# A gated cross-attention layer with experts on one core: the shared MLP two chunks behind, tokens and experts in one block, and a new place for one maximum

## The edit

Two things change. In the attention, VectorE's hand-written order within a step puts the maximum of head 8 and the spread of the first eight maxima ahead of the second low keys (`k_low(t + 2, 1)`), which stood ahead of both. In the token stage the shared MLP runs two chunks behind the router instead of one, over ten steps written out without a loop, with a third buffer for the transposed h; tokens and experts become one block, with the banks of PSUM, the hidden tiles and two semaphores in common. SyncE now waits for the scatters' count itself ahead of expert 0's rows, and stores the last two chunks of x + MLP behind the row loads of experts 0 and 1. The attention's weights and context buffers are given back before the later stages are laid out.

The diff, cut to its core:

```diff
@@ VectorE, attention step
                     if x:
                         maximum(t + 1, 7)
                         minus_max(t + 1, 0)
-                    if p:
-                        k_low(t + 2, 1)
-                    if x:
-                        spread_max(t + 1, 0)
                     if clips:
                         clip(t, 3)
                     if x:
                         maximum(t + 1, 8)
+                        spread_max(t + 1, 0)
+                    if p:
+                        k_low(t + 2, 1)
+                    if x:
                         maximum(t + 1, 9)
@@ tokens
-        hT = pair("h_T", [128, KH, CN])
+    hT = [sb(f"h_T{s}", [128, KH, CN]) for s in range(3)]
-            for c in range(2):
-                step(c, c % 2, True, c > 0)
-            with eng.Fori(1, NC // 2 - 1) as it:
-                for s in range(2):
-                    step(it * 2 + s, s, True, True)
-            for c in range(NC - 2, NC + 1):
-                step(c, c % 2, c < NC, True)
+        for c in range(NC + 2):
+            step(c, 0 <= c < NC, 0 <= c - 1 < NC, 0 <= c - 2 < NC)
@@ tokens, SyncE
-                for c in range(NC):
-
-                    sp.wait_ge(added, 2 * c + 2)
-                    sp.dma_start(out[c * CB:(c + 1) * CB, :, :].rearrange("b t d -> t b d"),
-                                 m.x[:, c * CB:(c + 1) * CB, :]).then_inc(m.base_stored, 16)
+        for c in range(NC - 2):
+            store_base(sp, m, out, c)
@@ tokens, VectorE
+        def step(c, lead, route, mlp):
+            s = c % 2
+            if route:
+                below_max(c - 1)
+            if mlp:
+                hidden(c - 2, s, 0)
+            if lead:
+                statistics(c, s)
+            elif route:
+                choose(c - 1)
+                place(c - 1, 1 - s)
+            if mlp:
+                hidden(c - 2, s, 1)
+            if lead:
+                normalise(c, s)
+            if mlp:
+                hidden(c - 2, s, 2)
+                if c > 2:
+                    add(c - 3, 1)
+            if lead and route:
+                choose(c - 1)
+            if lead:
+                base(c, s)
+            if mlp:
+                add(c - 2, 0)
+            if lead and route:
+                place(c - 1, 1 - s)
@@ tokens, TensorE
+        def step(c, lead, route, mlp):
+            s = c % 2
+            if mlp:
+                for f in range(NF):
+                    gate_up(c - 2, s, f)
+                    if route and not lead and f == 1:
+                        positions(c - 1)
+                if c > 2:
+                    down(c - 3, 1 - s, 1)
+            if lead:
+                transposes(c, s)
+            if mlp:
+                down(c - 2, s, 0)
+            if lead:
+                if route:
+                    positions(c - 1)
+                logits(c, s)
@@ experts, SyncE
+            if isinstance(e, int) and e == 0:
+                sp.wait_ge(m.rows_scattered, 16 * 2 * B)
+            if isinstance(e, int) and e == 2:
+                for c in range(NC - 2, NC):
+                    store_base(sp, m, out, c)
@@ build
+        of_tokens, of_experts = tokens(nc, ctx, ins, m, out), experts(nc, ctx, ins, m, out)
+        with nc.Block() as block:
+
+            @block.sync
+            def _(sp):
+                of_tokens[0](sp)
+                of_experts[0](sp)
...
```

More of the change, by code:

```diff
@@ new lines, in sb, with pair, sem @@
+    def sb(name, shape, dt=F32):
+        return ctx.enter_context(nc.sbuf_tensor(name, shape, dt))
+    def pair(name, shape, dt=F32):
+        return [sb(f"{name}{s}", shape, dt) for s in range(2)]
+    def sem(name):
+        return ctx.enter_context(nc.semaphore(name))
+    w = m.expert_w
+    rows = pair("rows", [RN, RT, D + 2])
+    at_f = pair("output_row", [RN, RT], U32)
+    weight = pair("row_weight", [RN, RT])
+    out_rows = out.rearrange("b t d -> (b t) d")
+    xT = pair("rows_T", [128, KH, CAP])
@@ new lines, in experts, with over_experts, new, on_sync @@
+    down_done, y_done = sem("expert_down_done"), [sem(f"y_done{i}") for i in range(2)]
+    def over_experts(eng, step):
+        for e in range(4):
+            step(e, e % 2, e // 2)
+        with eng.Fori(2, E // 2 - 1) as it:
+            for s in range(2):
+                step(it * 2 + s, s, it)
+        for e in range(E - 2, E):
+            step(e, e % 2, e // 2)
+    def new(e):
+        return isinstance(e, int) and e < 2
+    def on_sync(sp):
+        def load(e, s, use):
+            if isinstance(e, int) and e == 0:
[3 more added lines that the diff above has]
+                    store_base(sp, m, out, c)
+            if not new(e):
+                sp.wait_ge(numbered, e - 1)
+                sp.wait_ge(t_done, 2 * e - 2)
+            sp.dma_start(rows[s][:, :, :],
+                         m.xg[bass.ds(e * CAP, CAP), :].rearrange("(p t) d -> p t d", t=RT)
+                         ).then_inc(rows_loaded[s], 16)
+            if not new(e):
+                sp.wait_ge(gu_done, NF * e - NF)
+                load_expert_gate_up(sp, ins, m, e, s)
+                sp.wait_ge(down_done, 2 * e - 2)
+                load_expert_down(sp, ins, m, e, s)
+        over_experts(sp, load)
@@ new lines, in on_scalar, with take, silu, step @@
+    def on_scalar(act):
+        def take(e, s):
+            for k in range(KH):
+                act.wait_ge(t_done, 2 * e + k + 1)
+                if not new(e):
+                    act.wait_ge(gu_done, NF * e - NF)
+                nc.scalar.activation(xT[s][:, k, :], tp[k][:, 0:CAP], ACT.Copy).then_inc(t_emptied, 1)
+        def silu(e, s, f):
+            n = NF * e + f
+            q = (f + s) % 2
+            act.wait_ge(gu_done, n + 1)
+            if not (isinstance(e, int) and n < 2):
+                act.wait_ge(hid_done, n - 1)
+            nc.scalar.activation(sg[q][0:FN[f], :], gp[q][0:FN[f], 0:CAP], ACT.Silu).then_inc(silu_done, 1)
+        def step(e, s, use):
+            silu(e, s, 0)
+            silu(e, s, 1)
+            if not (isinstance(e, int) and e == E - 1):
+                take(e + 1, 1 - s)
+            silu(e, s, 2)
+        take(0, 0)
+        over_experts(act, step)
@@ L1771, in build @@
+    return on_sync, on_vector, on_gpsimd, on_tensor, on_scalar
 def build(nc, ins, out):
```

985 lines of the change are left out of this document (445 added, 540 removed).

## The computation

```
L = einsum('bqhd,bkhd->bhqk', q, k) / 16 ;  A = softmax(clip(L))
O = layernorm(A @ v) ;  O = O + gelu(O @ Wo.T)
x = x + tanh(g_xattn) * O
h = layernorm(x)
probs = softmax(h @ router_w + router_b) ;  vals, idx = top_k(probs, 2)
pos = rank of the token among those of its expert ;  within = pos < C
experts' output = mlp_e(rows of expert e), times vals * within, summed per token
x = x + tanh(g_ffn) * (h + mlp_shared(h) + experts' output)
```

## The kernel as it stood

| | us |
|---|---|
| median of 3 runs (1140.59 to 1142.33) | 1140.91 |
| the profiled execution, its own time | 1139.43 |
| its span, first to last instruction | 1137.6 |

### Its profile

How to read it: one execution, slowest core, us unless ns; L and a number is a source line. 1 busy time by engine, 2 the same in 40 slices (tenths; PEclk the granted TensorE clock), 3 DMA queues, 4 the chain that set the end, 5 groups by cost and what they waited for, 6 DMA issues and landing times. The chain is left out here.

```text
span 1137.6 us, 21360 instructions
## 1 busy us (share of the span) xinstructions
PE 1024.1 (90%) x7428; PEld 684.5 (60%) x7428; DVE 684.9 (60%) x1988; ACT 581.5 (51%) x1096; POOL 720.7 (63%) x999
## 2 busy tenths in 40 slices
PE   3689999999999999999999964999947999999994
PEld 1466666767676767666676643656624566656662
DVE  4578787878788787878787733888831222212221
ACT  0557677776767676767777534667501111111110
POOL 2558778787878787787878641355650655565555
PEclk8799999999999999999999995999987999999998
DMA  6210112021111111120211004122112355556522
GB/s 187 57 52 24 56 39 58 22 59 39 42 37 46 52 28 53 39 59 21 59 39 30 10 2 116 34 60 66 51 44 80 79 119 120 112 113 132 132 58 20
DMA packets 73179, 69.66 MB, mean 61 GB/s; under 512 B 29416, under 2 KB 64128, under 8 KB 73082
## 3 DMA queue, kind: packets, MB, share of 16 engines
q1 hardware_dynamic: 40928, 59.73, 18.8%
q0 software_dynamic: 30720, 7.92, 5.1%
q10 hardware_dynamic: 1434, 0.75, 0.3%
HBM read 43.02 MB, written 26.33 MB: 61 GB/s over the span
## 5 line engine op out<-in xcount | busy, mean ns | idle before, releaser
L600 DVE TENSOR_REDUCE score_max<-max_ring 100x1 f32<-100x361 f32 x512 | 264.1, 527 | 110.7 <-PE max_ring L899 107.6
L739 ACT ACTIVATE probs<-scores 120x800 f32<-120x800 f32 (+1 forms) x192 | 160.7, 837 | 55.6 <-PE scores L923 54.1
L899 PE MATMUL max_ring<-k_hi_and_lo,q_block_hi 128*100 128x361 bf16 x512 | 166.6, 331 | 21.1 <-DVE score_max L600 21.0
L446 POOL TENSOR_TENSOR q_block_lo<-minus_max_T,half_rows_bf 64x400 bf16<-64x400 bf16 x128 | 108.6, 849 | 106.2 <-ACT minus_max_T L777 98.9
L1642 POOL DMA_INDIRECT out<-y,output_row x64 | 126.7, 1980 | 25.3 <-issue 25.3
L1757 DVE TENSOR_TENSOR expert_hidden<-expert_silu,expert_up_psum 128x500 f32<-128x500 f32 (+1 forms) x48 | 32.4, 674 | 176.4 <-ACT expert_silu L1726 176.4
L1726 ACT ACTIVATE expert_silu<-expert_gate_psum 128x500 f32<-128x500 f32 (+1 forms) x48 | 28.1, 585 | 213.0 <-PE expert_up_psum L1680 213.0
L919 PE MATMUL scores<-q_block_hi,k_hi_and_lo 128*120 128x400 bf16 (+1 forms) x384 | 132.6, 345 | 0.0
L923 PE MATMUL scores<-q_block_lo,k_hi_and_ones 128*120 128x400 bf16 (+1 forms) x384 | 127.7, 333 | 0.0
L427 POOL TENSOR_TENSOR q_block_hi<-q_hi_twice,pairmask_bf 128x800 bf16<-128x800 bf16 x64 | 95.9, 1519 | 27.3 <-ACT q_hi_twice L724 27.3
L955 PE MATMUL sum_bank<-probs,v 120*32 120x100 f32 (+1 forms) x3072 | 105.7, 255 | 6.5 <-ACT probs L739 6.4
(11 more groups left out here) (200 smaller groups left out, 1942.6 us busy)
## 6 DMA issues: line engine op xcount, KB each, us to landing
ctx_raw<-in_ctx SPq DMA_DIRECT2D x32, 360.0 KB
expert_rows_weighted<-zeros SPq DMA_DIRECT2D x16, 503.9 KB
rows<-expert_rows_weighted SPq DMA_DIRECT2D x16, 503.9 KB
k_hi_and_ones<-k_hi_and_lo SPq DMA_DIRECT2D x64, 90.2 KB, 2.3
expert_gate<-in_w_gate SPq DMA_DIRECT2D x16, 352.0 KB, 5.9
expert_up<-in_w_up SPq DMA_DIRECT2D x16, 352.0 KB, 8.3
expert_down<-in_w_down SPq DMA_DIRECT2D x16, 256.0 KB, 2.9
x<-in_x SPq DMA_DIRECT2D x8, 400.0 KB
```

Of the source, the lines that this page charges most:

```text
L446: nc.gpsimd.tensor_tensor(qbl[b % 3][other, k, 4 * c:4 * c + 4, :], mT[other, :].unsqueeze(1).to_broadcast([64, 4, LQ]), m.half_b[other, : ...
L600: nc.vector.reduce_max(mx[b % 2][:, h ^ 4:(h ^ 4) + 1], mring[h % 2][0:LQ, 0:LK], axis=X).then_inc(max_emptied[h % 2], 1)
L739: nc.scalar.activation(probs[u % 2][0:KN[u % KT], :, :].rearrange("p (c h) q -> p c (h q)", c=2), scores[0:KN[u % KT], :, 0:4 * LQ], ACT.E ...
L899: nc.tensor.matmul(bank, qbh[b % 3][:, k, j, :], keys, start=not clips, stop=True).then_inc(max_filled[h % 2], 1)
```

## Expected

TensorE bounds the kernel, movable only at its attention waits for VectorE's maximum and the token stage's two ends. Attention 16.0 plus token stage 13.0 gives 29.0: 1139.4 - 29.0 + 1.5 = 1112 us, range 1105 to 1124.

## On the chip

The kernel now needs 2.3% less time.

The changed kernel took 1114.55 us (median of four runs, 1112.89 to 1115.91) against 1140.75 us (four runs, 1138.8 to 1142.33): a ratio of 0.9765, 95% interval 0.9747 to 0.9783. The forecast was 1112, the range 1105 to 1124. The profiled execution took 1112.89 us (span 1111.1), 26.5 less than that of before, where 29.0 were forecast.

The account below looks back on a forecast made before the run.

Parts of the forecast that it names:

- The 28 stalls: Attention, each full step: TensorE's wait for head 8's maximum before head 10's scores goes, 28 x 0.47, 13.4 us.
- "0.2 us spare" at bank K1: Attention: the low keys free the bank at 309.1, the transpose behind head 10 needs it at 309.29, leaving 0.2 us.
- The K1 rival: Attention: the transpose behind head 10 stalls for 0.3 of the 0.47 at bank K1; attention gives 5, 1123 us; chance 0.13.
- The spread's price: Attention, VectorE: the spread takes 0.17 us at its new place; at 0.58 only 7.6 us would be gained.
- The fill steps: Attention, outside the 28: stalls of 2.07 and 1.33 us with the same cause, 1.3 gained of each, 2.6 together.
- The late step: Attention, step at 639.67, where the spread meets wide GpSimd work: taken as 0, between 1.2 lost and 2.3 gained.
- the slower rival: Attention: the spread is held through GpSimd's o_gained and o_ln, low keys behind it, 33 us lost, 1161 us; chance 0.03.
- The token stage: Token stage into experts: TensorE ends the MLP at 848.8, then starts expert 0 without a gap; 13.0 us gained.
- step 8: Token stage: begins at 814, loses transposes and logits, gains a wait for chunk 7's choice, set equal; takes 16.3 us.
- The low clock at the front: Token stage, ahead of the first MLP gate matmul: TensorE may start slow after standing still, adding 1.8 us, to 717.6.
- the rule behind it: Start of expert 0: the later of TensorE's own end (848.8) and the rows' landing (847.1) decides.
- the signs that the prediction named: Right: step 0.47 shorter, first MLP gate some 13 us after first logits; wrong: the transpose waiting for low keys.

Follow-up runs that it names:

- spread_first: The changed kernel with the spread moved ahead of head 8's maximum on VectorE; 1111.6 us, ratio 0.9729.
- plain_scalar: The kernel of spread_first with one more VectorE instruction, a 1x1 tensor_scalar behind head 12's maximum; 1107.07 us, ratio 0.9690.
- add_late: The kernel of spread_first with GpSimd's addition into x made to wait for VectorE's qnT pair; 1121.93 us, ratio 0.9840.
- after_again: The changed kernel run once more without edits, on the chip of the run with all gaining edits; 1114.61 us, ratio 0.9764.
- tail: The kernel of spread_first with chunk 7's positions behind step 8's third hidden tile and the last four down halves alternating between two banks; 1107.63 us, ratio 0.9710.
- two_blocks: The changed kernel with token stage and experts in two blocks again, the MLP still two chunks behind; 1125.81 us, ratio 0.9885.

## Afterwards

### Why the prediction came out right, and where its steps did not

**The 28 stalls: right in kind, the term too large (13.4 forecast, 10.3 measured).** The maximum, the spread and the low keys ran as laid out, to some hundredths of a us. Two sizes failed. The stall was read as the row's idle time, 0.47; between heads 9 and 10 it was 0.64, since the page counts idle time only from the modelled end of the matmul before (308.06 + 1.03), under which the next could have begun. By the same slip head 10 could go 0.17 earlier than "309.57 - 0.47", and with it the transpose: the "0.2 us spare" at bank K1 was none. The K1 rival, priced at 0.3 a step, came true at 0.12 to 0.15 and moved some 4 us; spread_first gives back 0.08 of it. The third piece, 0.12 at the qnT pair, was in no step of the prediction ("the work is the same; only its order moves"); plain_scalar shows that the order itself has a price. 0.64 - 0.15 - 0.12 = 0.37.

**The spread's price: right.** It took 0.16 to 0.17 in the full steps. The Trainium skill (SBUF — State Buffer, Who interferes with whom) has VectorE's instructions of this kind and GpSimd's exclude one another for the whole instruction. The traces agree where GpSimd's work is wide: the negation of add_late ends with the addition, and the spread of the late step after, 2.92 us, with the pair of q_block_lo. They do not agree at the power, beside which all full steps' spreads took their 0.17; in spread_first the spread lies wholly inside it (317.44 to 317.61, the power 317.13 to 318.14). The slower rival, 1161, did not come, but for one step.

**The fill steps: 2.6 forecast, 4.2 measured.** From the first transposes to the first copy of the sums it is 45.3 us and no longer 49.5. The stalls went as forecast, with 0.74 left for the low keys in the first step; but with the 2.07 of the earlier trace rows the granted clock had also fallen (0.64 from 57.5 to 60 us; a value projection there took 1.80 and now takes 1.03), and that came back on top.

**The late step: 0 taken, 0.7 lost.** The sign was open between 1.2 lost and 2.3 gained. Timelines of VectorE, GpSimd and TensorE after:

```profile
622.60 2.92 DVE L593 TENSOR_SCALAR minus_max_spread<-minus_max 100x8 f32<-100x8 f32 x1
625.56 1.20 DVE L572 SCALAR_TENSOR_TENSOR k_hi_and_lo<-ring,key_offset,k_hi_and_lo 64x361 bf16<-64x361 f32 x2
```

```profile
622.50 3.00 POOL L437 TENSOR_TENSOR q_block_lo<-q_lo,headmask_bf 128x800 bf16<-128x800 bf16 x2
```

```profile
626.91 0.28 PE L964 MATMUL ring<-ident,minus_max_spread 100*128 100x100 f32 x1 [2.76 <-DVE k_hi_and_lo L572]
```

The spread starts 0.10 behind GpSimd's pair, is held through it, and the low keys stand behind it: the mechanism of the slower rival, in one step of 32.

**Two terms that no step had.** TensorE's first transposes come at 30.6 us after and at 32.8 before. In the profiles of the twelve experiments they came between 30.8 and 34.1, whatever the kernel; these 2.2 us are not the change's. In the last attention step the granted clock fell (0.67 from 661 to 664.5 us): the step took 15.3 us, 13.8 before, so 1.5 was lost. That is no effect of the change either, as after_again took 13.8 there. 2.2 + 4.2 + 10.3 - 0.7 - 0.1 - 1.5 = 14.4 of the 14.6.

**The token stage: right in its order of events, its end 1.8 us late.** In the clock of before (14.63 added): the first MLP gate 716.5 (717.6 forecast), step 8 815.2 (814), the MLP's end 850.6 (848.8), the scatters' end 839.6 (838.4), the rows 847.5 (847.1), expert 0's first gate group 852.3 (850.8). TensorE's own end decides, as forecast. Two terms were too small. The low clock at the front had been given 1.8, all of it ahead of the first gate group. That group came 1.1 early, but then it and the first up group took 3.01 + 2.87 us, where a step at the high clock has 1.59 + 1.51: 2.8 more, and step 8 begins 1.2 late. Step 8 took 17.2 us, not 16.3: it loses 2.5 of transposes and logits and gains two waits, not one, 2.22 for chunk 7's choice and 0.94 for VectorE's addition, which the transposes had covered but for 0.25. So 11.8 and not 13.0. tail and two_blocks show that the rule behind it (the later of the rows' landing and TensorE's end) was right.

In sum the forecast stood 2.5 us below, 1.4 in the attention and 1.2 in the token stage. The 1.4 is so small partly by luck: the 28 stalls were 3.1 too large, which 1.6 more at the fill and a start-up of 2.2 that owes nothing to the change more than covered, while the late steps and the fallen clock took 2.3.

Of the signs that the prediction named, most came as said: few waits for the maximum, a spread of 0.17, no gap ahead of expert 0, its first matmuls at the high clock. A sign of being wrong came too, a wait of the transpose for the low keys, listed twice and in every full step too short for the list. A full step is 0.37 shorter and not 0.47, and the first MLP gate matmul comes 15.3 us behind the first logits and not 13, which does not go with the prediction's own 717.6 (16.4 behind 701.21).

### What to carry to other kernels

When a stall on a busy engine is priced from the profile, measure it from start to start of the neighbours against a step without it, and look what else is then free by only a tenth or two of a us: here two such places took 0.27 of 0.64. A stall that goes also moves the other engines against each other, so look for the short instruction that will now meet a wide one on GpSimd. And before a wait between two stages is worked on, find out which of the two arrivals is later, and by how much: what the earlier one gains counts for nothing, and what the later one gains counts only up to the other.

### What the runs showed of the hardware

- On VectorE the qnT pair (a tensor_scalar with scale and offset from SBUF) began 0.08 us before the copy ahead of it had ended when the last arithmetic instruction before had been the spread or a 1x1 tensor_scalar, and 0.02 to 0.04 behind its end when it had been the low keys, with maxima and a copy in between: 0.48 against 0.60, in all steps of all kernels that were read. Whether the form of that instruction or the partition at which it read SBUF decides is open; the rows fit the partition and not the form.
- GpSimd's wide instructions hold VectorE's small tensor_scalar to their end (0.54 for 0.17; 2.92 and 2.49 through a pair of them), its 128x4 power of 1.01 us does not (0.16 to 0.17 beside or inside it).
- The last attention step has waits of 0.93, 1.37 and 0.93 us on TensorE. In some profiles the granted clock held through them (13.8 us), in others it fell (15.3 to 17.3).
- Matmuls without use ahead of the token stage took its first logits from 2.85 to 1.58 us. Seven ahead of chunk 1's transposes, with a wait of 0.95 behind them, took the second logits from 2.83 to 1.61; six, with waits of 1.55 and 1.71 behind them, left them at 2.83. The first gate group took 3.0 in every one of these kernels.
